# Layer 0 of a four-layer graph network: when the dense blocks, the window stores and the setup run

### What does this kernel compute?

```python
def _L0_gnn_ref(x, edge_row, edge_col, edge_val, W):     # called with row = src, col = dst
    msgs = edge_val[:, None] * x[edge_col]
    agg = jax.ops.segment_sum(msgs, edge_row, num_segments=N_NODES)
    return agg @ W.T
...
x = _layernorm(x + _L0_gnn_ref(x, src, dst, edge_weight, L0_gnn_W), axis=-1)
x = _layernorm(x + _L1_gnn_ref(...), axis=-1)      # two convolutions, edge counts as weights
x = _layernorm(x + _L2_gnn_ref(...), axis=-1)      # edge weights
x = _layernorm(x + _L3_gnn_ref(...), axis=-1)      # edge counts
```

### What does the change do?

- Setup: only the operations that the first step needs come before the steps. The rest runs on DVE inside them: `scatter_rows` before step 0, `unit_places_known` after step 0, `unit_keys` after step 1. The zeroing is issued in pieces as its source is made, and in the order copy 0, four loads of x rows, copies 1 and 2. The parameters of all layers are loaded after the steps.
- The dense blocks' buffers move from the buffer of the weighted (hot) windows (in accT) and the row buffers into the tensor that holds the parameters later; they start six steps after the last unit of window 3 (step 65) and end two steps earlier.
- `place_units` weighs units by 1.25 (first window), 1.0 and 1.4 (windows after the last hot one), and begins at step 3 instead of 1.
- Each window is stored in eight parts over two or three steps, each part after the one before of its kind has landed; clearing waits for the parts it needs.
- The operations that prepare the turns run in pieces in steps 40 to 55; only the part that needs the last unit stays behind it. Wherever engines waited for everything of the setup, they now wait for what they use.

```diff
+PARTS = 8
+PART = LAST // PARTS
...
+def stored_by(w, p):
+
+    turns = (0, 3, 6, PARTS) if w < HWIN else (0, 4, PARTS)
+    at = p - FINAL[w].step - 3
+    return range(turns[at], turns[at + 1]) if 0 <= at < len(turns) - 1 else range(0)
+
...
-    cost = lambda u: 1.2 + 0.7 * u.k if u.hot else 0.2 + 0.051 * u.n + u.k * (0.35 + 0.0128 * u.n)
-    total, t, hot = sum(cost(u) for u in UNITS), 1.0, None
+    cost = lambda u: 1.15 + 0.67 * u.k if u.hot else 0.2 + 0.051 * u.n + u.k * (0.35 + 0.0128 * u.n)
+    beside = lambda u: 1.25 if TURN[u.w] == 0 else 1.0 if TURN[u.w] < LASTHOT else 1.4
+    total, t, hot = sum(cost(u) * beside(u) for u in UNITS), 3.0, None
...
-DENSE0 = cleared_at(HWIN - 1, 3) + 1
-BYACT = DENSE0
+DENSE0 = FINAL[XWIN - 1].step + 6
+BYACT = cleared_at(HWIN - 1, 3) + 1
 
 
 def dense_step(t):
-    return DENSE0 + t * (NCOLD - 2 - DENSE0) // NT
+    return DENSE0 + t * (NCOLD - 4 - DENSE0) // NT
...
-    Dn = [areg[:, 6272 + 512 * i:6784 + 512 * i].rearrange("p (w s) -> p w s", w=XWIN) for i in range(2)]
-    TT = [areg[:, 7296 + 512 * i:7808 + 512 * i].rearrange("p (w s) -> p w s", w=XWIN) for i in range(2)]
-    xw = Z[:, 10:10 + XWIN, :]
-    HO = XS[:, 0:2, :]
...
+    Dn = [weights[:, 512 * i:512 * i + 512].rearrange("p (w s) -> p w s", w=XWIN) for i in range(2)]
+    TT = [weights[:, 1024 + 512 * i:1536 + 512 * i].rearrange("p (w s) -> p w s", w=XWIN) for i in range(2)]
+    xw = weights[:, 2048:3072].rearrange("p (w d) -> p w d", w=XWIN)
+    HO = W3
...
-    for k in range(COPIES):
-        s_zero[k].on(sp.dma_start(A[AR * k:AR * k + 6272, :].rearrange("(p r) d -> p (r d)", p=128), zeros[:, 0:49 * D]), 16)
-        s_zero[k].on(sp.dma_start(A[AR * k + 6272:AR * k + AR, :], zeros[0:AR - 6272, 0:D]), 16)
...
+    link(v.tensor_scalar(base0[:, :], low[0:1, :], float(LAST), None, ALU.min))
+    rows_known = s_d.n
...
+    def scatter_rows():
+
+        s_cst.by(v)
+        s_q.by(v)
+        link(v.tensor_scalar(pidx[:, :], pidx[:, :], float(N), None, ALU.add))
+        link(v.tensor_copy(srcA[:, :, :], srcf[:, :, :]))
+        for k in range(1, COPIES):
+            n = len(range(k, NG * CG, COPIES))
+            v.tensor_scalar(srcAv[:, bass.ds(k, n, COPIES)], srcv[:, bass.ds(k, n, COPIES)], float(AR * k), None, ALU.add)
+        link(v.tensor_scalar(spare[:, :, :], srcf[:, :, :], -1.0, pidx[:, 0:1], ALU.mult, ALU.add))
...
+    def unit_places_known():
+
+        u = 0
+        for lo, hi, k, n in CLASSES:
+            m = (hi - lo) // k
+            part3 = lambda ap: ap[:, lo:hi].rearrange("p (u k) -> p u k", k=k)
+            link(v.tensor_tensor(part3(off), part3(cm)[:, :, 0:1].broadcast_to([128, m, k]), part3(wb), ALU.subtract))
+            link(v.tensor_scalar(off[:, lo:hi], off[:, lo:hi], 0.0, float(W - n), ALU.max, ALU.min))
...
+    def unit_keys():
+
+        offi = off.bitcast(I32)
+        link(v.tensor_scalar(offi, idx[:, 0:HOT], 7, None, ALU.logical_shift_right))
+        for lo, hi, k, n in CLASSES:
+            link(v.tensor_scalar(key[:, lo:hi], offi[:, lo:hi], float(n), 1.0, ALU.mult, ALU.add))
+        link(v.tensor_tensor(key, key, wb, ALU.add))
...
+    def zero_copy(k):
+
+        to = A[AR * k:AR * k + 6272, :].rearrange("(p r) d -> p (r d)", p=128)
+        for b in range(4):
+            lo, hi = 3200 * b, min(3200 * b + 3200, 49 * D)
+            s_q.by(sp, b + 1)
+            s_zero[k].on(sp.dma_start(to[:, lo:hi], zeros[:, lo:hi]), 16)
+        s_zero[k].on(sp.dma_start(A[AR * k + 6272:AR * k + AR, :], zeros[0:AR - 6272, 0:D]), 16)
+
+    def load_weights():
+
+        for dst, src in [
+            (W0[:, :, :], halves(a["L0_gnn_W"])), (W1[:, :, :], halves(a["L1_gnn_W1"])), (W2[:, :], a["L1_gnn_W2"]),
...
-        s_d.by(sp)
+        zero_copy(0)
+        s_rnd.by(sp, iota_made)
+        s_d.by(sp, rows_known)
...
-            sp.wait_ge(s_azw, HWIN)
-            sp.wait_ge(s_amw, NUW)
-            sp.wait_ge(s_aww, 16 * HWIN)
+            sp.wait_ge(s_aww, 16 * PARTS * XWIN)
...
-        def window_out(w):
-
-            if w < HWIN:
-                sp.wait_ge(s_aew, FINAL[w].hots + 1)
-                sp.dma_start(Awd[w, :, :], Aww).then_inc(s_aww, 16)
-            sp.wait_ge(s_ae, max(max(u.turns) for u in UNITS if u.w == w) + 1)
-            if TURN[w] >= 2:
-                sp.wait_ge(s_aw[TURN[w] % 2], 16 * (TURN[w] // 2))
-            sp.dma_start(Ad[w, :, :], Aw[buffer_of(w)]).then_inc(s_aw[TURN[w] % 2], 16)
+        def window_out(w, parts):
+
+            if parts[0] == 0:
+                sp.wait_ge(s_ae, max(max(u.turns) for u in UNITS if u.w == w) + 1)
+                if w < HWIN:
+                    sp.wait_ge(s_aew, FINAL[w].hots + 1)
+            kind, before = TURN[w] % 2, PARTS * (TURN[w] // 2)
+            for k in parts:
+                columns = slice(PART * k, PART * k + PART)
+                if w < HWIN:
+                    if PARTS * w + k:
+                        sp.wait_ge(s_aww, 16 * (PARTS * w + k))
+                    sp.dma_start(Awd[w, :, columns], Aww[:, columns]).then_inc(s_aww, 16)
+                if before + k:
+                    sp.wait_ge(s_aw[kind], 16 * (before + k))
+                sp.dma_start(Ad[w, :, columns], Aw[buffer_of(w)][:, columns]).then_inc(s_aw[kind], 16)
...
-                if FINAL[w].step + 1 == p:
-                    window_out(w)
+                if stored_by(w, p):
+                    window_out(w, stored_by(w, p))
...
-            sc.wait_ge(s_aw[TURN[w] % 2], 16 * (TURN[w] // 2 + 1))
+            sc.wait_ge(s_aw[TURN[w] % 2], 16 * (PARTS * (TURN[w] // 2) + (i + 1) * PARTS // 4))
...
+        for i in range(4):
+            load_x(i)
+        for k in range(1, COPIES):
+            zero_copy(k)
+        s_q.by(sp)
+        for e in (sc, pool):
+            s_cst.by(e)
...
+        s_mm.of(sp, ("dense", NT - 1))
+        for t in (NT - 2, NT - 1):
+            s_st[t % 2].of(sp, ("dense", t))
+        load_weights()
...
+        def not_covered(step):
+
+            if step == 0:
+                uncovered(cur[:, :, :], dst0[:, :, :])
+            elif step == 1:
+                link(v.tensor_copy(cur[:, 0:G0, :], groups(cov[:, 0:CG * G0])))
+                link(v.tensor_tensor(cur[:, :, :], cur[:, :, :], dst0[:, :, :], ALU.add))
+            elif step == 2:
+                link(v.tensor_tensor(cur[:, :, :], cur[:, :, :], shifts(NG), ALU.add))
+                link(v.tensor_reduce(most2[:, 0:1], cur[:, :, :], AX.XY, ALU.max))
+            elif step == 3:
+                start_rounds()
+
         def left_over():
 
-            remaining(G0)
-            link(v.tensor_reduce(most2[:, 0:1], cur[:, :, :], AX.XY, ALU.max))
-            start_rounds()
...
+            if i == 0:
+                unit_places_known()
+            if i == 1:
+                unit_keys()
+            if 40 <= i < 56 and i % 4 == 0:
+                not_covered((i - 40) // 4)
...
+    for e in (pool, pe, v, sc, sp):
+        s_w.by(e)
...
```

More of the change, by code:

```diff
@@ L161, in place_units @@
                 u.step = int(t)
-                t += cost(u) * room / total
+                t += cost(u) * beside(u) * room / total
         hot = w if w < HWIN else hot
@@ L369, in build @@
     halves = lambda ap: ap.rearrange("(k p) n -> p k n", p=128)
[L370 to L378, removed]
     s_cst, s_d = count("s_cst"), count("s_d")
@@ L395, in build @@
         s_q.on(sc.activation(zeros[:, 3200 * b:3200 * b + 3200], nought[:, 0:1].broadcast_to([128, 3200]), ACT.Identity))
-    s_q.by(sp)
     s_io.on(pool.iota(iti, pattern=[[1, W]], base=0, channel_multiplier=0))
@@ L415, in build @@
     pool.memset(ones[:, :], 1.0)
+    pool.memset(cnt[:, :, :], 0.0)
     s_cst.on(pool.memset(epsc[:, :], EPS))
     s_q.on(sc.activation(degB[:, :], onesb[:, 0:1].broadcast_to([128, AW]), ACT.Identity))
-    for k in range(COPIES):
-        s_zero[k].on(sp.dma_start(A[AR * k:AR * k + 6272, :].rearrange("(p r) d -> p (r d)", p=128), zeros[:, 0:49 * D]), 16)
-        s_zero[k].on(sp.dma_start(A[AR * k + 6272:AR * k + AR, :], zeros[0:AR - 6272, 0:D]), 16)
+    ohk_area = early[:, 6874:6874 + OHRING * UC // 2]
     s_mn, s_par, s_rnd = count("s_mn"), count("s_par"), count("s_rnd")
@@ L425, in build @@
     neg = red[:, 1024:1024 + NG * CG]
-    dstf, cm = rb[:, 3584:4368], rb[:, 4368:5152]
-    wb, off, tmp = (rb[:, o:o + HOT] for o in (5152, 5936, 6720))
+    dstf, cm = rb[:, 6112:6896], rb[:, 6896:7680]
+    wb, off, tmp = (ohk_area[:, HOT * i:HOT * (i + 1)] for i in range(3))
     cmg = cm.rearrange("p (g c) -> p g c", c=CG)
@@ L436, in build @@
     s_par.on(pool.partition_all_reduce(cm, neg, 128, RMAX))
+    s_io.by(v)
+    low = red[:, 256:256 + NG]
+    tmpi = red[:, 2048:2048 + NG * CG].bitcast(I32)
+    srcv, srcAv = srcf.rearrange("p g c -> p (g c)"), srcA.rearrange("p g c -> p (g c)")
+    link(v.tensor_scalar(tmpi, idx[:, :], 63, None, ALU.bitwise_and))
+    link(v.tensor_copy(srcl, tmpi))
+    link(v.tensor_tensor(tmpi, idx[:, :], tmpi, ALU.subtract))
```

(82 more changed lines are left out.)

### What did one profiled run look like?

How to read it: one execution, slowest core, us unless ns; L and a number is a source line. 1 busy time by engine, 2 the same in 40 slices (tenths; PEclk the granted TensorE clock), 3 DMA queues, 4 the chain that set the end, 5 groups by cost and what they waited for, 6 DMA issues and landing times. The chain is left out here.

```text
span 3885.7 us, 59624 instructions
## 1 busy us (share of the span) xinstructions
PE 2964.5 (76%) x19203; PEld 2164.0 (56%) x19220; DVE 1977.1 (51%) x6765; ACT 1273.2 (33%) x3485; POOL 2455.6 (63%) x2237
## 2 busy tenths in 40 slices
PE   4998877788888596888578867677767664889885
PEld 3776655566667473444366643556656553445453
DVE  6888876767776472322423344333333543234446
ACT  3566666668788470000100024000111311011112
POOL 2877777767776756665556657666656564656553
PEclk9999998889999797999688875888888876999997
DMA  7677777788888876666366657444444446666664
GB/s 260 85 145 143 132 133 110 148 189 179 169 183 182 225 263 174 199 203 192 87 168 187 182 150 232 147 132 142 144 133 120 139 127 225 183 194 204 194 187 125
DMA packets 499215, 652.72 MB, mean 168 GB/s; under 512 B 80110, under 2 KB 440988, under 8 KB 494172
## 3 DMA queue, kind: packets, MB, share of 16 engines
q0 software_dynamic: 153600, 258.41, 33.7%
q1 hardware_dynamic: 271454, 331.80, 26.6%
q10 hardware_dynamic: 73854, 58.70, 4.8%
HBM read 434.19 MB, written 214.52 MB: 167 GB/s over the span
## 5 line engine op out<-in xcount | busy, mean ns | idle before, releaser
L878 POOL DMA_INDIRECT rows_buf<-T,idx x888 | 848.8, 956 | 513.2 <-issue 237.1
L1645 POOL DMA_INDIRECT A<-rows_buf,big x572 | 901.4, 1576 | 368.6 <-issue 148.0
L969 PE MATMUL PSA<-S,rows_buf 128*128 128x128 bf16 (+2 forms) x5904 | 619.3, 262 | 250.7 <-issue 161.3
L969 PEld LDWEIGHTS PSA<-S,rows_buf 128*128 128x128 bf16 (+2 forms) x5904 | 560.4, 151 | 336.8 <-issue 205.5
L1029 DVE TENSOR_TENSOR accT<-PSA,accT 128x256 f32 (+2 forms) x354 | 132.6, 374 | 1201.0 <-remote 737.2
L878 POOL DMA_INDIRECT rows_buf<-X,idx x528 | 504.3, 955 | 303.8 <-issue 139.1
L1509 DVE TENSOR_TENSOR accT<-PSA,accT 128x392 f32 (+5 forms) x366 | 240.1, 656 | 181.1 <-issue 61.3
L1349 PE MATMUL PSA<-XRS,rows_buf 128*128 128x256 f32 x1144 | 310.9, 396 | 7.0 <-ACT rows_buf L1359 7.0
L790 ACT ACTIVATE accT<-accT,vec 128x500 f32<-128x500 f32 (+3 forms) x26 | 17.7, 693 | 802.3 <-issue 415.9
L1359 ACT ACTIVATE rows_buf<-PSA 128x512 f32<-128x512 f32 x286 | 167.9, 594 | 204.1 <-PE PSA L1349 166.3
L1349 PEld LDWEIGHTS PSA<-XRS,rows_buf 128*128 128x128 f32 x1144 | 208.6, 196 | 33.0 <-issue 9.5
(11 more groups left out here) (322 smaller groups left out, 5942.3 us busy)
## 6 DMA issues: line engine op xcount, KB each, us to landing
XRS<-Ad SPq DMA_DIRECT2D x128, 512.0 KB
Ad<-accT SPq DMA_DIRECT2D x28, 1568.0 KB
rows_buf<-Ad SPq DMA_DIRECT2D x72, 512.0 KB
XRS<-in_xpad SPq DMA_DIRECT2D x192, 128.0 KB
A<-accT SPq DMA_DIRECT2D x3, 6272.0 KB
Awd<-accT SPq DMA_DIRECT2D x6, 3136.0 KB, 10.3
rows_buf<-T,idx POOLq DMA_INDIRECT x888
rows_buf<-A SPq DMA_DIRECT2D x24, 512.0 KB, 6.4
```

What stands on the lines that cost most here:

```text
L878: s_hg[slot(i)][j // 2].on(pool.indirect_dma_start(Gv(slot(i), j), None, table, bass.IndirectOffsetOnAxis(idx[:, c:c + 1], 0)), 16)
L969: last = pe.matmul(PS[bank_of(i)][0:F, W * h:W * h + W], Gv(slot(i), j)[:, o:o + F], hits[:, i % SRING, j, :], start=j + part == 0, stop=j ...
L1645: pool.indirect_dma_start(A, bass.IndirectOffsetOnAxis(tgt[:, c:c + 1], 0), G[:, i % RING, j, :], None, compute_op=ALU.add).then_inc(s_k[n ...
```

### What were the times without the change?

| | |
|---|---|
| median of 3 runs | 3888.66 us (3885.08 to 3888.81) |
| profiled execution, its own time | 3886.88 us |
| span of the profile | 3885.7 us |
| busy PE / DVE / ACT / POOL | 2964.5 / 1977.1 / 1273.2 / 2455.6 us |
| first instruction of the steps | 49.6 us |
| indirect DMAs of the steps | 76.9 to 1292.0 us |
| mean granted clock of TensorE | 0.881 |

### Faster or slower?

New time over old: 1.0029, so close to no change.

The kernel with the change takes 3896.11 us (median of 33 runs), the kernel before 3885.08 us (33 runs): the ratio is 1.0029, 95% interval [1.0019, 1.0039], so it is slower by 0.29%, some 11 us. The forecast was 3844 us.

What follows compares the result with a forecast made beforehand. The prediction took layer 0's indirect adds into A to set the pace, with PE and DVE often near 80% busy. Its terms, -18 - 24 - 5 + 2 = -45 us, gave 3844 us, range 3808 to 3876.

Steps and rivals of the forecast that it cites:

- way to the other side: Layer 0's early steps: weight 1.4 adds units; 80 steps longer by 0.5 us cost 40 us, about 3920 us; slower 0.09.
- the first sentence: Layer 0: the indirect adds into A set the pace; 572 need about 1058 us of the 1215 us they took.
- Stores in parts: Layer 0's window stores: no single bursts, dense traffic moved to the middle; saves a sixth of 140.6 us landing waits, 24 us.
- The start: Setup before layer 0's steps: about 25 us moves behind the first step; first add 25 us earlier, 18 us survive.
- Turn preparation and late units: Preparing the turns in pieces and the late units: saves 5 us together.
- parameters at the end: Parameters of all layers loaded after the steps: costs 2 us back.

### Why was the prediction wrong?

**The main cause.** The change as a whole is 0.29% slower because its new unit placement costs about 0.6 to 0.8%, more than the rest gains. With the new costs and weights put alone into the kernel before, it took 1.0057 [1.0043, 1.0071] of the time, 22 us more; with them taken out, the changed kernel took 0.9948 [0.9928, 0.9968] instead of 1.0029, 31 us less. The weight of 1.4 on the late windows leaves the early ones fewer steps: 165 instead of 147 units lie in steps 20 to 79, and these steps take 557.8 instead of 494.7 us; 36 us come back in the later steps. Steps are timed here and below from DVE's add into the degrees of one step to that of the next.

**Why moving units is not neutral.** In the kernel before with only the placement changed, each of 20 units moved into steps 20 to 79 cost 2.2 us and each that left the late steps gave back 1.4 us. Part of both prices is the place of the mark at step 80: the first step of the last hot window, a long one, moved from step 81 to 73, from the late steps to the early ones. The net, 15.5 us at the last step, doesn't hang on that. The early units are mostly of hot windows, which are built twice (with counts and with weights). The timeline of the changed kernel around a hot window's first unit, start us, us, DVE:

```profile
383.29 0.67 DVE L1543 TENSOR_TENSOR accT<-PSA,accT 128x490 f32 x1 [8.12 <-issue]
383.88 0.66 DVE L1553 TENSOR_TENSOR accT<-PSA,accT 128x490 f32 x1
...
386.16 0.66 DVE L1543 TENSOR_TENSOR accT<-PSA,accT 128x490 f32 x1
387.69 0.67 DVE L1553 TENSOR_TENSOR accT<-PSA,accT 128x490 f32 x1 [0.86 <-PE PSA L1499]
```

Every hot unit has two adds out of PSUM, of counts and of weights (L1543 and L1553), one behind the other, and PE waits for the first before it builds the next. What held the first of them for 8.12 us is ACT, which clears the window buffer ahead of it:

```profile
377.02 2.91 ACT L1560 ACTIVATE accT<-nought 128x1568 f32<-128x1568 f32 x2
379.82 1.60 ACT L1565 ACTIVATE accT<-accT,neg 128x1568 bf16<-128x1568 bf16 x1
...
381.40 1.60 ACT L1565 ACTIVATE accT<-accT,neg 128x1568 bf16<-128x1568 bf16 x1
```

That stop is in both kernels: the first step of a hot window takes 15.3 us on average before and 16.4 after, in steps 20 to 79, where steps with two or three units take 7.4 to 8.0 us before. It shows what crowding meets. A window may begin only when the last user of its buffer is stored and cleared; so where units are packed tighter, the window ends sooner and steps without any unit follow, five in steps 20 to 79 where before had one. These five took 7.6 us each, while the steps with three units rose from 7.35 us (27 of them before) to 8.87 us (25 after), new windows' first steps left out. The packing bought steps that are hardly shorter when empty, though the marks give an empty step the tail of the full one before it. That this accounts for the whole price is argued from these averages, not tried by itself. Nor is it shown why the placement costs 31 us in the changed kernel and 22 us in the one before; the intervals (0.43 to 0.71% for the kernel before, about 0.6 to 1.0% for the changed one) allow the same price.

**The steps of the prediction that failed** are two. The larger one is a term that the sum left out: more units in the early steps were priced at 40 us as a way to the other side, but entered the sum with nothing. They cost 22 us alone and 31 us in the changed kernel, which turns a gain into a loss. The other is the first sentence, that the adds into A set the pace, so that waits of POOL for a landing add (140.6 us) are time to be won. With half of the 572 adds left out, 529 us of POOL's time, the last step came only 21 us earlier and the last add 37 us, and the kernel took 0.9912 [0.9878, 0.9945] of before. What the adds do hold is the end of the layer, where the next part waits for the last of them.

What bears on the steps stood further down in the same view of the kernel before, under who waited for these adds:

```profile
who waited for it (us, times):
  POOL A L1645: 145.8, 78
  ACT rows_buf L1359: 32.0, 14
```

The first row is POOL waiting for its own adds, and by itself that holds no other engine. The adds hold the steps where ACT can't refill one of the four message buffers, and that is 32.0 us in all, of which 8.9 and 6.9 us come in two stops of ACT at 589 and 607 us. With half of the adds left out the kernel gains 11.7 us at just this place, between steps 65 and 69. It gains another 10.6 us between steps 89 and 98, where no such wait of ACT is in the trace; the cause of that part stays open.

**Stores in parts, forecast -24 us: 0.** Eight parts instead of one cut POOL's waits for landing from 126.9 to 31.0 us in the changed kernel, and its waits for messages and row numbers rose from 61 to 147 us; the ratio is 1.0029 with parts and 1.0036 without. With the old placement it is 0.9948 with and 0.9944 without. But the zero is a sum of two effects. With parts the last step comes 10.6 us later than with whole stores (13.9 us with the old placement), and the last add into A follows the last step 10.6 us sooner (7.3 us). The waits of the 572 adds thus had slack for most of the way and little at the end, and the parts took from the steps what they gave to the end. A sixth of the 140.6 us was a guess without a source.

**The start, forecast -18 us (the first add 25 us earlier, 18 of them left): about right, not tried by itself.** The first step moved from 61.1 to 33.6 us, 27.5 us, and 16.7 us of it are left at step 20. With the placement of before put back, the changed kernel is still 20.3 us ahead at step 40, 16.6 us at the last step and 20 us at the last add, and it gains 0.5 to 0.6%, that is 20 to 22 us, with stores whole or in parts. The earlier dense blocks and the prepared turns are in that figure too; no run has the new setup alone, so that the start is nearly all of it is argued from the marks up to step 40. What was lost on the way is in POOL's timeline of the changed kernel:

```profile
46.87 1.90 POOL L1690 DMA_INDIRECT A<-rows_buf,big  x1 [24.37 <-DMA A<-accT]
65.17 1.56 POOL L1690 DMA_INDIRECT A<-rows_buf,big  x1 [16.40 <-DMA A<-accT]
67.03 1.54 POOL L1690 DMA_INDIRECT A<-rows_buf,big  x1 [0.30 <-issue]
```

The first add went out when the first copy of A was zero, 30.0 us earlier than before, and the second waited 16.4 us more for the second copy. It is only 13.9 us ahead of its time before (79.11 us).

**Turn preparation and late units, -5, and parameters at the end, +2: not tried by themselves.** The adds of the turn followed the last step's after 2.34 us of idle time instead of 0.30, with 9 us of parameter issues and the last window's parts on SP ahead of the turn's load; the cause was not isolated. In the changed kernel SP also issued the x rows of the last three steps late, 4.3 to 6.7 us before the first product of their messages, where every step of the kernel before had 16 us or more. With whole stores it was 18 us or more there, so the waits for parts are what delayed them; PE isn't seen to wait for these rows.

**The way to the other side** that the prediction named, more units in the early steps where PE was 96.64% and DVE 88.73% busy, is what happened, at 22 to 31 us instead of its 40. That units would move there could be counted from the diff, so its price belonged in the sum. Nor is it due to an engine being full, as the prediction had it: in 450 to 550 us PE is 73% busy after and 82% before. The parts of the account don't add up independently of each other. The old placement in the changed kernel gives both -20 us for the rest and +31 for the placement, so that these meet the measured +11 us is no test. With the 22 us that the placement cost alone, the sum would be +2 us; the 9 us that are left lie within what the intervals allow, and no run assigns them.

### What carries over to other kernels?

A wait of the engine with the most constant work is worth nothing until it is shown that others wait for that engine: read who waited for it (here 32.0 us beside 140.6), or leave out half of its work and look at the stage's end. A time that doesn't move can be two effects that cancel, so look at the marks inside the stage too. When a change gives some work more steps, it gives other work fewer: count the items per stretch in both schedules and price them from the trace, as a term of the sum and not as a risk. Where a stage may begin only after a buffer is stored and cleared, packing its work tighter can end in steps without work, as here.

### What did the runs show of the hardware?

Nothing in kind, but two sizes. An indirect add of 128 rows of 256 floats starts every 1.85 us when nothing holds it, and how long POOL waits for it to land hung on the stores beside it. In the changed kernel, with windows stored in one DMA of 1.6 MB (3.1 MB for weights), these waits were 126.9 us in layer 0; with stores of 196 KB (392 KB), each behind the landing of the one before, 31.0 us.

The marks of the steps can be compared between chips, within limits. The kernel before took 3885.08 us on one chip and 3862.88 on another. The changed kernel on the first, and the same with late dense blocks on the second, reach each step up to 45 within 0.6 us of each other. From step 50 they are 2.2 us apart, though the dense blocks begin only at 65, so a difference of that size between two single executions says nothing.
